# A causal mask added by two row halves of the array instead of one full array, and a first copy moved behind the first rows

## What was changed

Three things. First, each head's mask is now added by two matmuls of 64 rows instead of one of 128. Head 0 does it with the rows 0 to 63 alone and head 1 with the rows 64 to 127, which are the rows that its scores use. As each half of the array can read only its own half of the partitions, a second copy of the identity and the mask is needed in which the halves are exchanged (`ident16x`, `mask16x`). The order is head 0, head 1, head 0, head 1. Second, VectorE makes these copies at the start, by four instructions, behind a wait for the third of GpSimd's constants. Third, the copy to `filled` with its wait for the eight tables stands behind the first normalised rows (`norm_in(0)`).

```
+        ident16x = sb("ident16x", [P, P], BF16)
+        mask16x = sb("mask16x", [P, 2, P], BF16)
...
-                    pe.wait_ge(consts_v, 4)
-                for h in range(2):
-                    if h:
-                        wait(pe, a_PA, at(b, PAIRS, s))
-                    pe.matmul(sc[:, score_bank(w, h), P:P + S].rearrange("p (a j) -> p a j", a=2), ident16[:, :],
-                              mask16[:, :, :], start=True, stop=False, skip_group_check=True)
+                    pe.wait_ge(consts_v, 5)
+                for n in range(2):
+                    for h in range(2):
+                        if h and n == 0:
+                            wait(pe, a_PA, at(b, PAIRS, s))
+
+                        own, mask = (ident16, mask16) if h == n else (ident16x, mask16x)
+                        r = slice(h * DH, (h + 1) * DH)
+                        pe.matmul(sc[:, score_bank(w, h), P:P + S].rearrange("p (a j) -> p a j", a=2), own[r, :],
+                                  mask[r, :, :], start=(n == 0), stop=False, skip_group_check=True)
...
-            dve.wait_ge(tables_ready, 8)
-            dve.tensor_copy(filled[:, :], region[:, :]).then_inc(v_filled, 1)
+            dve.wait_ge(consts, 3)
+            LEFT, RIGHT = slice(0, DH), slice(DH, P)
+            for a, z in ((LEFT, RIGHT), (RIGHT, LEFT)):
+
+                dve.tensor_copy(ident16x[a, :], ident16[z, :])
+                ins = dve.tensor_copy(mask16x[a, :, :], mask16[z, :, :])
+            ins.then_inc(consts_v, 1)
...
             norm_in(0)
+            dve.wait_ge(tables_ready, 8)
+            dve.tensor_copy(filled[:, :], region[:, :]).then_inc(v_filled, 1)
             dve.wait_ge(a_wqk, 1)
```

## What the kernel has to compute

```
q, k, v = heads of rmsnorm(layernorm(x)) @ Wq, @ Wkv        # 16 heads of 64
sim  = einsum('bhid,bhjd->bhij', q, k) * SCALE
sim  = where(triu(ones, k=1), -finfo.max, sim)               # causal mask
out  = sigmoid(gates) * (softmax(sim) @ v)
x    = x + out @ Wout
x    = x + retention(layernorm(x), ctx, ctx)
sel  = top_k(layernorm(x) @ Wg, 3)                           # experts of each token
x    = x + sum over sel of weight * (gelu(x @ Wup + bup) @ Wdown + bdown)
```

## Baseline

| what | value |
|---|---|
| median of three runs | 515.9 us |
| the profiled execution, its own time | 517.08 us |
| its span, first to last instruction | 515.3 us |
| mean granted TensorE clock | 0.972 |
| instructions | 12330 |
| PE busy | 456.6 us (89%) |
| VectorE busy | 389.6 us (76%) |
| ScalarE busy | 329.5 us (64%) |
| GpSimd busy | 253.8 us (49%) |

### Profiler output for the unedited kernel

One profiled execution on the slowest core, in us unless ns is written; L12 is line 12 of the kernel. 1 busy time (PEld: TensorE's weight loads), 2 busy tenths in 40 slices (PEclk: granted clock), 3 DMA queues, 4 the chain that ended last, 5 costly groups with the idle time before them and its releaser, 6 DMA issues.

```text
span 515.3 us, 12330 instructions
## 1 busy us (share of the span) xinstructions
PE 456.6 (89%) x3500; PEld 372.8 (72%) x3500; DVE 389.6 (76%) x1359; ACT 329.5 (64%) x1001; POOL 253.8 (49%) x398
## 2 busy tenths in 40 slices
PE   1679998999999999999999999986798998999980
PEld 1457786877678688687777868764576888999980
DVE  4765567987888788888888878888788746765566
ACT  3558866875776686687757758753543665776650
POOL 4500005167455625636654462585264785666761
PEclk9999999999999999999999999998898998999995
DMA  8990000000000000000000000299301142222239
GB/s 269 368 234 1 1 0 3 1 17 16 10 0 26 10 5 15 21 5 10 21 10 0 26 10 5 68 197 152 74 22 49 41 115 62 69 67 62 64 105 226
DMA packets 43875, 31.66 MB, mean 61 GB/s; under 512 B 3795, under 2 KB 40071, under 8 KB 43840
## 3 DMA queue, kind: packets, MB, share of 16 engines
q1 hardware_dynamic: 39936, 24.22, 19.0%
q0 software_dynamic: 3472, 6.49, 4.0%
q10 hardware_dynamic: 432, 0.53, 0.3%
HBM read 18.91 MB, written 13.04 MB: 62 GB/s over the span
## 4 chain that ended last, share of the span: by engine, by line
PE 57%; DVE 19%; ACT 9%; issue 6%; POOL 4%; SPq 2%; DMA 1%; DVEq 0%; ACTq 0%; POOLq 0%
PE zb L819 8%; PE sc L858 6%; PE ob L887 6%; PE xb L936 5%; PE ob L1098 5%; PE zb L1098 4%; PE xb L961 3%; ACT pT L677 3%; PE tb_a L871 2%; PE tb_a L819 2%; PE tb_b L871 2%; PE sc L819 2%; ACT p_sb L670 2%; PE sc L852 2%; ACT p_sb L668 2%
## 5 line engine op out<-in xcount | busy, mean ns | idle before, releaser
L661 ACT ACTIVATE qk<-zb 128x512 f32<-128x512 f32 x64 | 38.3, 598 | 66.8 <-PE zb L819 66.8
L530 POOL TENSOR_TENSOR spare_p<-tri 128x1 f32<-128x1 f32 x71 | 14.7, 207 | 122.9 <-DVE xn L1295 64.8
L610 POOL DMA_INDIRECT results_by_token<-y_sb,row_i x59 | 59.4, 1006 | 21.0 <-issue 20.8
L668 ACT ACTIVATE p_sb<-sc,nmx 128x128 f32<-128x128 f32 x128 | 47.0, 368 | 33.3 <-DVE nmx L1214 33.0
L670 ACT ACTIVATE p_sb<-sc,nmx 128x256 f32<-128x256 f32 x128 | 61.0, 476 | 0.0
L858 PE MATMUL sc<-qk 64*128 64x256 f32 (+1 forms) x512 | 60.6, 356 | 0.2 <-ACT qk L661 0.2
L887 PE MATMUL ob<-pT,v_sb 128*64 128x256 f32 (+1 forms) x512 | 56.4, 342 | 1.0 <-DVE oT L1232 1.0
L858 PEld LDWEIGHTS sc<-qk 64*128 64x128 f32 x512 | 45.1, 190 | 15.6 <-issue 10.2
L543 POOL DMA_INDIRECT tokens_by_expert<-packed,slot_i x48 | 47.7, 993 | 9.3 <-issue 8.1
L1232 DVE TENSOR_TENSOR oT<-ob,pT 128x256 f32<-128x256 f32 x64 | 26.8, 419 | 25.6 <-PE ob L887 25.6
L887 PEld LDWEIGHTS ob<-pT,v_sb 128*64 128x64 f32 x512 | 31.4, 137 | 19.8 <-issue 8.8
(11 more groups left out here) (301 smaller groups left out, 1345.9 us busy)
## 6 DMA issues: line engine op xcount, KB each, us to landing
tokens_by_expert<-padding SPq DMA_DIRECT2D x12, 390.0 KB, 7.4
xg<-tokens_by_expert SPq DMA_DIRECT2D x24, 130.0 KB, 2.2
wup_all<-in_L_ffn_Wup SPq DMA_DIRECT2D x1, 3072.0 KB, 14.2
wdn_all<-in_L_ffn_Wdown SPq DMA_DIRECT2D x12, 256.0 KB, 6.0
wkv_sb<-in_L_attn_Wkv SPq DMA_DIRECT2D x2, 512.0 KB, 6.4
ctx_b<-in_ctx SPq DMA_DIRECT2D x8, 128.0 KB, 2.1
out<-x_all SPq DMA_DIRECT2D x4, 256.0 KB, 3.6
results_by_token<-y_sb,row_i POOLq DMA_INDIRECT x59
```

The source lines that it names most:

```text
L610: pool.indirect_dma_start(out=ys, out_offset=bass.IndirectOffsetOnAxis(ap=row_i[:, u, a:a + 1], axis=0), in_=y_sb[:, u, a, :], in_offset=None,
L668: act.activation(p_sb[:, w, h, 0:P], sc[:, k, S:S + P], ACT.Exp, bias=nmx[:, w, 0, n:n + 1], accum_out=total[:, w, 0, h:h + 1])
```

## A guess before measuring

PE was first suspect up to the experts' stage, but only masks on its parts of the critical chain count. 0.5 + 0.8 + 1.6 = 2.9 us off a 515.9 median gives 513.0; 8-in-10 range 509.5 to 517.0.

## Measured

New time over old: 0.9929, so faster.

| kernel | median us | lowest to highest | runs | profiled execution: time, span, mean clock |
|---|---|---|---|---|
| before | 517.25 | 514.83 to 518.12 | 9 | 517.08, 515.3, 0.972 |
| changed | 513.56 | 510.82 to 515.37 | 9 | 514.87, 513.1, 0.962 |

The ratio is 0.9929, with a 95% interval from 0.9907 to 0.9952: 3.7 us faster, between 2.5 and 4.8. The prediction was faster, by 2.9 us, to 513.0. It was reckoned from a median of 515.9 of three runs; the nine runs here have 517.25, so the gains, 2.9 and 3.7, are the fairer comparison.

What follows compares the result with a forecast made beforehand.

Steps and rivals of the forecast that it cites:

- The price of a step: PE, first mask to second round of scores: 0.64 us becomes 0.44 to 0.48; 0.18 saved behind weigh.
- The first batches: Batch 0, without retention beside it, and the start of the next batch: together 0.8 us gained.
- A turn: One turn of the loop: 0.07 + 0.11 + 0.09 = 0.27 us kept, 1.6 us over six such stretches.
- step 7: In a loop turn, head 1's mask waits for a_PA: 0.04 to 0.08 us saved, taken as 0.07.
- step 3's saving: Masks behind weigh in a loop turn: what they save is lost in PE's wait for xN_hi.
- Step 0's margin: About 0.1 us between a_PA and head 1's mask, which will wait some 0.07; 0.11 saved.
- The start: Statistics start at 4.9 instead of 5.46, and what follows moves with them: 0.5 us gained.
- Batch 7 and the experts' stage: End of the kernel: VectorE, GpSimd and DMA lead, everything moves as one, 0 gained.
- Rival 1: VectorE's and ScalarE's waits move along with PE, nearly all is kept: 8.7 us, 507.2; chance 0.10.
- Rival 2: Mask halves don't run side by side, identity loads exposed: slower by 4.9, 520.8; chance 0.12 with slow start copies.
- Rival 3: Halves run side by side but no load hides within one row group: 0.2 us faster, 515.7; chance within a shared 0.23.
- Rival 4: Start gains nothing, tighter a_PA waits eat half the loop's gain: 1.2 us, 514.7; chance within a shared 0.23.

Runs made afterwards that it cites:

- no_mask: Kernel before without the causal mask: mask matmuls left out, the scores overwrite the bank; 515.19 us, a single run.
- narrow_last: Changed kernel with the second round of masks, just ahead of the scores, cut to 128 columns from 256; 515.24 us, a single run.
- start_only: Kernel before with only the copy to filled and its wait moved behind norm_in(0), no copies or new masks; 517.19 us, ratio 1.0015.
- pool_dma_later: Changed kernel with GpSimd's issue of the padding rows' DMA moved behind its wait for the tables' load; 513.23 us, a single run.
- before_again: Kernel before, unchanged, run and profiled once more; 514.26 us, a single run.

## Afterwards

### Why the prediction was right, step by step

The sign, the mechanism and the size held: 3.7 us by the medians, where 2.9 were forecast, and 3.49 up to batch 7 step 1 by the first trace (3.02 and 1.66 by the two others, which have the costly half clock in batch 0). A turn is 0.40 to 0.42 shorter in all three. Among its steps some were too small, one too large: the loop and the first batches by 0.9 too small, the start by 0.3 too large. That the second error offsets a part of the first is luck.

- **The price of a step** was right: 0.44 to 0.48 from the first mask to the second round of scores, measured 0.45. The 0.19 to 0.20 saved behind `weigh` is the upper end of the 0.16 to 0.20, not the 0.18 I took: the identity's load costs 0.01 with 64 rows as with 128. `no_mask` and `narrow_last` show the two parts of the reading apart, the seam (by shape) and the exposed f32 load (hidden only behind as long a matmul).
- **The first batches**: 0.99 measured for 0.8, in the profile whose early half clock was harmless.
- **A turn**: 0.41 by the maxima for 0.27. By the shifts of PE's and VectorE's instructions step 7 gave 0.09 (forecast 0.07), step 0 0.15 (0.11) and step 2 0.11 (0.09). The fourth part was missing from the sum: I took step 3's saving as wholly lost in the wait for xN_hi, but the maxima of step 4 have shifted by 0.06 more than those of step 3 (-2.43 against -2.37). That was the mis-sized term. ScalarE's rows in step 3 of batch 4 show where the 0.06 arises, first before, then after:

```profile
205.86 0.60 ACT L661 ACTIVATE qk<-zb 128x512 f32<-128x512 f32 x1 [2.24 <-PE zb L819]
206.35 0.36 ACT L668 ACTIVATE p_sb<-sc,nmx 128x128 f32<-128x128 f32 x1
```

```profile
203.29 0.60 ACT L663 ACTIVATE qk<-zb 128x512 f32<-128x512 f32 x1 [1.93 <-PE zb L821]
203.92 0.37 ACT L670 ACTIVATE p_sb<-sc,nmx 128x128 f32<-128x128 f32 x1
```

  The exponentials, on which xN_hi follows, need VectorE's maxima (done at 206.25, and at 203.89 after) and stand behind the copy of qk, which PE releases. Before, they started 0.10 behind the maxima, still behind the copy; now the copy is earlier and they start 0.03 behind. This is read from the rows; no run tests it. Steps 4 to 6 are lost as forecast: the maxima of steps 4 to 7 of batch 4 all have a shift of -2.43.
- **Step 0's margin**: that head 1's mask would wait some 0.07 for `a_PA` was right: it stands 0.06 behind head 0's.
- **The start** is the step that was over-sized: 0.21 for 0.5. The statistics did start at 4.99 (4.9 forecast), and the copies were through at 4.07 (4.3 forecast). But I took the chain behind the statistics to move as one, and didn't look at what GpSimd does beside it: its DMA issue held the next small operation until 6.21. `start_only` lost 0.10 to it, `pool_dma_later` nothing.
- **Batch 7 and the experts' stage**: 0 was forecast, and 1.3 were given back in the profile. `before_again` shows 3.0 between two executions of one kernel, and the time there goes with the clock, so the 0 is neither shown nor refuted.
- **Rival 1** (everything is kept, 8.7 us) fell by the waits: PE's at xN_hi and rg grew by 0.23 and 0.12, as forecast in place, the second by less than the 0.2 to 0.3 named.
- **Rival 2** (the halves one behind another) fell by the starts: it was to decide from 0.05 between the first two masks, and they stand within 0.01.
- **Rival 3** (no load hidden within one row group) fell by the 0.12 between the rounds and the 0.22 to the scores' second round. `narrow_last` shows where the hiding ends.
- **Rival 4**: its first half was half right (0.21 of 0.5 at the start), its second wrong: the tighter waits for `a_PA` ate 0.1 in step 7 and 0.05 in step 0, and these were in the sum.

### What to carry to other kernels

Where matmuls that use the array in different shapes stand in a row, read the seams from the starts of single matmuls: here the change of shape (0.09) and the exposed f32 load behind it (0.11) cost 0.2 us a time, and moving an operation into its neighbour's shape won that back although it doubled the number of matmuls. Only those steps count from which the other engine is late; find them by the waits of both sides, and take "lost in a wait" as an upper bound of the loss. If a chain of small VectorE operations is to start sooner, look at what GpSimd issues beside its new place. And before a microsecond or two is put down to a change, compare the stretches at half clock of the profiles.

### What the runs showed of the hardware that was not expected

- The two row halves of the array take matmuls in orders of their own: one of head 1's masks started 0.007 us behind head 0's first and 0.12 ahead of head 0's second, which is earlier in the program. A wait for a semaphore held both halves all the same (178.46).
- A VectorE operation of 0.17 us on 128x2 elements lasted up to 0.41 us, to 6.21, beside the end of GpSimd's DMA issue (5.31 to 6.25). One that ended at 5.92 was not held.
- Of one kernel, two executions differed by 3.0 us behind the loop, with the half clock in other places (0.91 and 0.86 granted at 336 to 372 us, 0.91 and 1.00 at 420 to 440). Over 14 profiles the time from batch 7 step 1 to the end went from 191.1 to 192.7 with 10.2 to 13.6 us at half clock, and from 193.7 to 195.3 with 17.0 to 23.8.
